# Gated cross-attention with a mixture-of-experts layer on one core: four half-group buffers for the gathered rows of the experts, and another order of the routed additions in the late tiles

**Profiler page.** How to read it: one execution, slowest core, us unless ns; L and a number is a source line. 1 busy time by engine, 2 the same in 40 slices (tenths; PEclk the granted TensorE clock), 3 DMA queues, 4 the chain that set the end, 5 groups by cost and what they waited for, 6 DMA issues and landing times.

```text
span 1290.7 us, 40530 instructions
## 1 busy us (share of the span) xinstructions
PE 1208.5 (94%) x15170; PEld 891.8 (69%) x15170; DVE 850.5 (66%) x1470; ACT 585.4 (45%) x1131; POOL 377.2 (29%) x454
## 2 busy tenths in 40 slices
PE   3878889999879999999999999999999999998998
PEld 2444445555357777778888888888888888876675
DVE  5879889999777799444555454444444444447887
ACT  3768778989787322233333333333333333322221
POOL 4557756666720000211110111111111101015652
PEclk9979889999989999999999999999999999999999
DMA  5665456555665131744221553116411142267674
GB/s 188 217 227 173 174 173 201 200 200 201 240 229 170 66 131 66 256 147 163 99 72 66 165 184 122 65 65 220 138 65 57 57 151 77 79 193 237 222 227 135
DMA packets 91601, 197.36 MB, mean 153 GB/s; under 512 B 12176, under 2 KB 12688, under 8 KB 91536
## 3 DMA queue, kind: packets, MB, share of 16 engines
q1 hardware_dynamic: 80816, 161.34, 36.3%
q0 software_dynamic: 10720, 35.14, 9.1%
HBM read 332.72 MB, written 64.49 MB: 308 GB/s over the span
## 4 chain that ended last, share of the span: by engine, by line
PE 75%; DVE 11%; issue 5%; DMA 3%; POOL 2%; ACT 1%; DVEq 1%; SPq 0%; ACTq 0%; POOLq 0%
PE PS L1649 42%; PE PS L1687 20%; DVE negm L999 5%; PE PS L1634 3%; PE PS L1469 3%; PE PS L1503 2%; DMA qB<-negT 2%; PE PS L1489 1%; DVE xn L985 1%; DVE wst L1028 1%; DVE rec L1012 1%; ACT x2n L870 1%; POOL whl L687 1%; PE PS L1511 1%; PE PS L1517 1%
## 5 line engine op out<-in xcount | busy, mean ns | idle before, releaser
L1649 PE MATMUL PS<-xT,wb 128*128 128x128 f16 (+1 forms) x4128 | 282.7, 230 | 8.2 <-issue 6.4
L1649 PE MATMUL PS<-uhl,wb 128*128 128x128 f16 (+1 forms) x4128 | 283.6, 229 | 1.2 <-DVE uhl L1253 1.2
L1649 PEld LDWEIGHTS PS<-xT,wb 128*128 128x128 f16 x4128 | 265.0, 98 | 19.4 <-issue 9.7
L1649 PEld LDWEIGHTS PS<-uhl,wb 128*128 128x128 f16 x4128 | 264.1, 98 | 13.2 <-DVE uhl L1253 1.4
L1687 PE MATMUL PS<-wb,ghl 128*128 128x512 f16 x1200 | 267.2, 379 | 0.0
L1687 PEld LDWEIGHTS PS<-wb,ghl 128*128 128x128 f16 x1200 | 116.0, 98 | 130.1
L914 ACT ACTIVATE sl<-PS,bb 128x128 f32<-128x128 f32 (+1 forms) x344 | 106.6, 387 | 193.6 <-PE PS L1649 184.3
L904 ACT ACTIVATE u<-PS,bb 128x128 f32<-128x128 f32 (+1 forms) x344 | 106.7, 387 | 176.0 <-PE PS L1649 170.1
L1260 DVE TENSOR_TENSOR g<-sl,u 128x512 f32<-128x512 f32 x102 | 70.3, 689 | 174.1 <-ACT sl L914 173.4
L738 POOL COPY ixr<-idx 128x2 int32 (+1 forms) x35 | 6.4, 183 | 599.2 <-PE PS L1634 599.2
L999 DVE TENSOR_REDUCE negm<-PS 128x8 f16<-128x1024 f32 x128 | 155.2, 1213 | 26.5 <-PE PS L1469 25.8
(11 more groups left out here) (156 smaller groups left out, 1436.3 us busy)
## 6 DMA issues: line engine op xcount, KB each, us to landing
wb<-wsc SPq DMA_DIRECT2D x219, 1024.0 KB
wst<-in_wall SPq DMA_DIRECT2D x32, 768.0 KB, 5.9
wsc<-whl SPq DMA_DIRECT2D x32, 768.0 KB, 4.3
ysl<-yb SPq DMA_DIRECT2D x43, 512.0 KB
bd<-in_bdown SPq DMA_DIRECT2D x74, 256.0 KB
X<-in_x SPq DMA_DIRECT2D x8, 1024.0 KB, 6.7
qB<-qT SPq DMA_DIRECT2D x32, 256.0 KB, 2.9
xnd<-xhl SPq DMA_DIRECT2D x32, 256.0 KB, 2.0
```

Source lines behind the costliest of these rows:

```text
L1649: ins = pe.matmul(bank_of(bank, t, m, kind), wb[:, j, l, k, w, m * P:(m + 1) * P], rhs(x, k)[:, ts], start=(n == 0), stop=(n == len(TERMS) ...
```

**Timings so far.**

| what | value |
|---|---|
| median of three executions | 1282.55 us (1279.67 to 1288.29) |
| the profiled execution, its own time | 1292.41 us |
| its span from first to last instruction | 1290.7 us |
| TensorE busy | 1208.5 us (94%) |
| VectorE busy | 850.5 us (66%) |
| GpSimd busy | 377.2 us (29%) |
| mean granted TensorE clock | 0.975 |
| chain that ended last | TensorE 75%, VectorE 11%, issue 5%, DMA 3% |
| busy in the stretch 1190 to 1220 us, of 30 us | TensorE 27.05, VectorE 25.66, granted clock 0.90 |
| busy in the stretch 1220 to 1250 us, of 30 us | TensorE 30.00, VectorE 25.81, granted clock 1.00 |

**Reference program.**

```python
# x (32,128,512), ctx (32,128,128); per batch: cross-attention (32 query heads, 8 key/value heads), then a mixture of experts
x = x + tanh(g_xattn) * attention(layernorm(x), ctx, ctx)
def moe(x):                       # 4096 tokens of 512; 7 routed experts, 2 per token; one shared expert
    gate = x @ Wr + br
    ids = top_k(gate + gate_bias, 2); probs = softmax of gate over the two chosen
    u = x @ Wup[e] + bup[e];  g = silu(u @ Wgate[e] + bgate[e]) * u;  eo = g @ Wdown[e] + bdown[e]
    out = sum over the two chosen of probs * eo
    su = x @ Wsu + bsu;  so = (silu(su @ Wsg + bsg) * su) @ Wsd + bsd
    return out + so
x = x + tanh(g_ffn) * moe(layernorm(x))
```

**Patch.** Four buffers for gathered pieces in place of two. The two new ones (`yh`) lie in the space that the weights of the routed experts (`wb`, buffer 0) hold until the last routed tile. Groups of four batches alternate between `yg` and `yh`; the gathers of piece m now wait for the additions of piece m-4. GpSimd's first two groups are gathered without any such wait. The order of the pieces in the late tiles changes:

| late tile | before | after |
|---|---|---|
| 0 | 0 | 0 |
| 1 | 1, 2, 3 | 1, 2 |
| 2 | 4, 5, 6 | 3, 4 |
| 3 | 7, 8 | 5, 6 |
| 4 | 9, 10 | 7, 8 |
| 5 | 11, 12 | 9, 10, 11 |
| 6 | 13, 14 | 12, 13, 14 |
| 7 | 15 | 15 |

VectorE's loop over late tiles 3 to 6 is written out instead of a loop with registers.

```diff
-        ixf = sb("ixf", [P, 4, 2], I32)
+        ixf = sb("ixf", [P, 8, 2], I32)
...
+        with ExitStack() as behind:
+            yh = sb("yh", [P, 4, 2, HID], F32, behind)
+        YG = [yg, yh]
         wb = sb("wb", [P, 2, 3, KT, 2, HID], F16)
...
-        yg_in = [sem(f"yg_in{j}") for j in range(2)]
+        yg_in = [[sem(f"yg_in{s}{j}") for j in range(2)] for s in range(2)]
...
-            def fetch(n):
+            def fetch(n, s, first):
 
                 for par in range(2):
-                    if not isinstance(n, int):
-
-                        g.wait_ge(added[par], 2 * n)
+                    at = 4 * s + 2 * par
+                    if not first:
+
+                        g.wait_ge(added[par], 2 * n - 2)
                         g.nop(nofuse=True)
-                    g.tensor_copy(ixf[:, 2 * par:2 * par + 2, :], pos[:, bass.ds(4 * n + 2 * par, 2), :]).then_inc(S["ix_ready"], 1)
+                    g.tensor_copy(ixf[:, at:at + 2, :], pos[:, bass.ds(4 * n + 2 * par, 2), :]).then_inc(S["ix_ready"], 1)
                     g.wait_ge(S["ix_ready"], SLOT_TILES + 2 * n + par + 1)
                     g.nop(nofuse=True)
                     for k in range(2):
                         for t in range(2):
-                            slot = 2 * par + t
-                            g.indirect_dma_start(out=yg[:, slot, k, :], out_offset=None, in_=ysl,
-                                                 in_offset=bass.IndirectOffsetOnAxis(ap=ixf[:, slot, k:k + 1], axis=0)).then_inc(yg_in[par], 16)
-            fetch(0)
-            with g.Fori(1, NB // 4) as n:
-                fetch(n)
+                            g.indirect_dma_start(out=YG[s][:, 2 * par + t, k, :], out_offset=None, in_=ysl,
+                                                 in_offset=bass.IndirectOffsetOnAxis(ap=ixf[:, at + t, k:k + 1], axis=0)).then_inc(yg_in[s][par], 16)
+            for s in range(2):
+                fetch(s, s, True)
+            with g.Fori(1, NB // 8) as m:
+                for s in range(2):
+                    fetch(2 * m + s, s, False)
...
-                                v.wait_ge(yg_in[par], 64 * (n + 1))
+                                v.wait_ge(yg_in[n % 2][par], 64 * (n // 2 + 1))
...
-                        v.scalar_tensor_tensor(out=res, in0=yg[:, slot, k, :], scalar=prb[:, k, bass.ds(b, 1)], in1=xv,
+                        v.scalar_tensor_tensor(out=res, in0=YG[n % 2][:, slot, k, :], scalar=prb[:, k, bass.ds(b, 1)], in1=xv,
                                                op0=ALU.mult, op1=ALU.add).then_inc(done, 1)
+            def add_pieces(pieces):
+
+                for m in pieces:
+                    add_routed(m // 2, m % 2)
+            PIECES = [[[], [], [0]], [[1], [], [2]], [[3], [], [4]], [[5], [], [6]], [[7], [], [8]],
+                      [[9], [10], [11]], [[12], [13], [14]]]
...
-                            v.wait_ge(yg_in[1], 64 * (n + 1))
+                            v.wait_ge(yg_in[n % 2][1], 64 * (n // 2 + 1))
...
-                if isinstance(late, int) and late == 1:
-                    add_routed(0, 1)
-                elif isinstance(late, int) and late == 2:
-                    add_routed(2, 0)
-                elif late is not None and not isinstance(late, int):
-                    add_routed(late, 1)
-                elif late is not None and following is None:
+                if late is not None and following is None:
                     routed_first(late)
+                elif late is not None:
+                    add_pieces(PIECES[late][0])
                 if following is not None:
                     split_u(i + 1, 1 - par, following)
...
-                if isinstance(late, int) and late == 1:
-                    add_routed(1, 0)
-                elif isinstance(late, int) and late == 2:
-                    add_routed(2, 1)
+                if late is not None and following is not None:
+                    add_pieces(PIECES[late][1])
                 down_out(i, par, kind, half)
...
-                    if isinstance(late, int) and late < 2:
-                        add_routed(late, late)
-                    else:
-                        add_routed(late + 1, 0)
+                    add_pieces(PIECES[late][2])
...
-            with v.Fori(SH_B0 // 2 + 2, N_TILES // 2) as h:
+            for h in range(SH_B0 // 2 + 2, N_TILES // 2):
                 for par in range(2):
                     tile(h, par, "late", "late", late=2 * h + par - SH_B0)
```

More of the change, by code:

```diff
@@ L1306, in routed_first @@
                         if k == 0 and t == 0:
-                            v.wait_ge(yg_in[1], 64 * (n + 1))
+                            v.wait_ge(yg_in[n % 2][1], 64 * (n // 2 + 1))
                         if k == 1:
                             v.wait_ge(S["cx"], 4 * n + 2 + t + 1)
-                        ins = v.scalar_tensor_tensor(out=X[:, b, :], in0=yg[:, 2 + t, k, :], scalar=prb[:, k, b:b + 1], in1=X[:, b, :],
+                        ins = v.scalar_tensor_tensor(out=X[:, b, :], in0=YG[n % 2][:, 2 + t, k, :], scalar=prb[:, k, b:b + 1], in1=X[:, b, :],
                                                      op0=ALU.mult, op1=ALU.add)
```

**Forecast.** TensorE was taken to set the pace in the late tiles; -9.6 us of stall given back plus 1.1 us at the tail made -8.5 us, from 1282.55 to 1274.0 us, range 1269.5 to 1280.5 us.

**Effect.** Change in run time: -0.39%.

Over 20 executions the changed kernel took 1278.83 us in the median (1274.34 to 1282.94); the kernel before took 1284.05 us over 20 executions (1278.21 to 1289.63). The ratio is 0.9961, with a 95% interval of 0.9948 to 0.9975. So the change makes the kernel faster by 0.39%: 5.0 us of 1284.05 us, with an interval of 3.2 to 6.7 us (the two medians lie 5.2 us apart). The forecast was 8.5 us, and 1274.0 us for the time.

A forecast was written before the change was run, and what follows sets the result against it.

The forecast's parts named there:

- What was lost before: TensorE's two long late turns, 23.84 and 18.84 us against 16.56 undisturbed, lose 9.6 us together, all expected back.
- the time that it started from: The kernel's time before the change, taken as 1282.55 us, from which 8.5 us were subtracted.
- What the rest of the loss was: In the long late turns, loss beyond the 4.85 us TensorE gap: matmuls at a granted clock of 0.90 after idling.
- That the stall would go: Late tiles 1 to 4 run like undisturbed tiles: the whole 9.6 us back, nothing below 16.56 us per tile.
- Why it would go: In the late tiles, piece 3 comes a good half tile later and its gathers no longer wait for piece 1.
- How much earlier the gathers go out: On GpSimd, the gathers of piece 3 go out about 3 us earlier.
- What the third piece costs: VectorE slips 0.7 us in late tile 5, covered by TensorE's margin, and 1.1 us in late 6, reaching the last tile.
- The way to the other side: Gathers crowd the DMA queues and third pieces stall the up layer in late 5 and 6; time ends near 1284 us.

**Why the prediction was wrong on the size, point by point.**

A turn is the time from TensorE's transposes in one tile to those in the next; late 0 to late 7 are the last eight tiles; a piece is four gathers on GpSimd and four additions on VectorE, and there are 16. The late part is the time from TensorE's turn of late 1 to the end. The kernel became faster by 5.0 us mainly because TensorE no longer stands in the turns of late 2 and 3, where two executions of the kernel before lost 5.6 and 9.6 us.

- **What was lost before: the step that failed.** The prediction read 9.6 us of loss from two long TensorE turns (23.84 and 18.84 us where 16.56 is undisturbed) and took them as what every execution loses. They came from one profiled execution, 1292.41 us where the median is 1284.05. A second trace of the same program lost 5.6 us (21.13 and 17.56 us). Piece 3 landed 4.0 us after its last issue there and at most 5.7 us in the first; TensorE's idle gap was 2.73 in place of 4.85 us, and the slower matmuls behind it took 7.08 in place of 7.67 us, where 5.24 is full pace. With 5.6 us for the term the sum is -5.6 + 0.5 = -5.1 us, and the timed difference is 5.0 us (3.2 to 6.7). The timings say the same by another way: the late part of a variant's trace and its timed difference from the kernel before together give the usual late part of the kernel before. From the changed kernel and five variants that is 122.8 to 124.5 us, a loss of 5.3 to 7.1 us and not 9.6. This is an estimate, as it takes one trace of each as usual for it; how the loss is spread over executions, and why a piece landed later in the first trace, was not traced.
- **Where the forecast time went wrong: the same step, and the time that it started from.** It was 1274.0 us, 4.8 us below the measured 1278.83. The stall that was taken too large gives 3.3 us of this, as the medians lie 5.2 us apart and not 8.5. The other 1.5 us is the median of three executions, 1282.55 us, where 20 gave 1284.05.
- **What the rest of the loss was: read wrong in part.** Of the 9.6 us, 4.85 us was the one long gap, and the prediction put the rest down to matmuls at a lower clock behind it. That holds for 2.4 us, in the same turn. In the next turn 1.6 us of the 2.3 us lost were short idle gaps inside the up layer, at a granted clock of 1.00, and their cause is not shown.
- **That the stall would go: right.** In the changed kernel the turns of late 1 to 5 take 16.55 us each. Its late part was 118.0 us, against 127.2 and 123.1 us in the two traces of before. This is the main cause of the measured gain. No turn came in below the undisturbed one, as forecast.
- **Why it would go: half right.** The prediction had both parts, the piece moved to a later place and the gathers that go out earlier, and it did not say how much each would bring alone. Neither alone brought a gain that can be measured: the new order with two buffers measured a ratio of 0.9989 (0.9961 to 1.0016), the four buffers with the old order 1.0011 (0.9992 to 1.0030), both together 0.9961 (0.9948 to 0.9975). The interval of the order alone overlaps that of both, but the traces part them: late parts of 122.6, 124.9 and 118.0 us. The cause beneath is GpSimd's pace: four gathers and a copy of indices cost it 6.4 us per piece, and three pieces in a TensorE turn of 16.55 us ask for one in 5.5 us. Two pieces per turn (8.3 us each) let GpSimd run ahead; four buffers store that lead, while with two buffers GpSimd stood 3.9 us for a free one in each such turn; the three-piece tiles at the end live off it. Without the lead they stall where they stand, in late 1 and 2 or in late 5 and 6. With the index copies taken away a piece cost GpSimd 5.2 us, and the old order with four buffers lost 0.2 us in place of 7.5. With half the bytes per gather and GpSimd near its old pace (6.3 us) it still lost 1.9 us, so the landing of the bytes sets the size of the stall beside the pace.
- **How much earlier the gathers go out: mis-sized, without effect.** The prediction said 3 us for piece 3. Counted from the turn of late 1, its last gather was issued by 18.6 us before and by 16.7 us after, so 1.9 us. The gathers no longer waited for a buffer, but several of them took longer (1.35 to 1.69 us in place of 0.95). VectorE asked for the piece 25.6 us after that point, where it asked after 19.7 us before: a third of a turn later and not the forecast half. The wait was gone all the same.
- **What the third piece costs: direction right, size half.** The prediction expected 1.1 us at the tail and none at the up layer. The tail is 35.24 in place of 34.72 us, 0.5 us more; with the three-piece tiles moved to late 3 and 4 it is 34.66 us again. The prediction had let VectorE enter late 6 with a slip of 0.7 us; its copy of the inputs there began 5.05 us into the turn, where it was 4.79 us before, so the slip was 0.3 us.
- **The way to the other side: not taken.** The prediction feared that gathers without pauses would crowd the DMA queues and that three pieces would stall late 5 and 6. The DMA engines were no fuller than before (busy for 0.77 of 1160 to 1200 us, against 0.74 and 0.79 in the two traces of the kernel before), and no piece of the changed kernel came late; its copy of the inputs for late 6 was in time by 0.4 us. With two buffers and the new order the stall did move there: 5.1 us were lost from the turn of late 6 on.

The clock's part is seen in these rows. Of the kernel before, two stretches at and behind the gap (columns: stretch, length, busy time of TensorE, its weight loads, VectorE, ScalarE, GpSimd, granted clock, DMA share, GB/s), then the same stretches of the changed kernel:

```profile
1186.00:1192.00 6.00, 1.15 (x9) 0.67 (x7) 4.15 (x7) 0.84 (x2) 2.18 (x4) 0.77 0.69 249
1191.00:1200.00 9.00, 8.65 (x54) 6.41 (x55) 7.36 (x14) 1.68 (x4) 5.54 (x7) 0.72 0.70 221
```

```profile
1186.00:1192.00 6.00, 6.00 (x38) 3.50 (x36) 4.86 (x9) 0.98 (x3) 4.31 (x6) 1.00 0.94 329
1191.00:1200.00 9.00, 9.00 (x83) 7.31 (x82) 7.03 (x12) 2.62 (x5) 6.70 (x8) 1.00 0.65 187
```

Both windows of the changed kernel have a granted clock of 1.00. Behind a gap of 4.85 us part of the matmuls ran at the lower level of 1.2 GHz (a mean of 0.72 of 2.4 GHz over 9 us), and the up layer took 7.67 in place of 5.24 us: 2.4 us of the 7.3 us that this turn lost came from the clock. The Trainium skill says in "TensorE: Matmul & The Clock Gate", section "HAM oscillation — how this bites in real kernels", that a wait for DMA between bursts of matmuls lets the clock drop, so that the next burst starts slow. The trace agrees: the clock was 0.72 behind the gap and 1.00 without it, and this turn lost half as much again as the gap's own length. The second trace of the kernel before gives 4.6 us lost for a gap of 2.73 us. Shorter gaps cost no clock here: with four buffers in the old order the up layer took 5.41 us behind a gap of 0.90 us, and with half rows 5.41 us behind 1.69 us.

**What to carry to other kernels.**

Before buffers are added between a producer and a consumer, compare the producer's time per item with the rate at which the consumer asks for it in its densest stretch. If the producer is the slower one there (6.4 against 5.5 us here), deeper buffers helped only together with an order that lets it build a lead first. With four buffers a shorter issue per item (5.2 us) did as much in the old order. A stall read from one profiled execution is the stall of that execution, and where its time lies above the median it need not be what others lose: look at a second trace before it goes into a sum.

**What the runs showed of the hardware that was not expected.**

- A gather of 256 KB occupied GpSimd for 0.95 us and another 0.30 us passed to the next one, and some took 1.35 to 1.69 us, for a reason that is not shown. Halving the bytes left this unchanged (0.95 and 0.30 us, with some at 1.35 and 1.46), so it does not go by the bytes.
- In the changed kernel a gather landed 3.9 us (into `yg`) and 4.4 us (into `yh`) after its issue in the median between 1160 and 1200 us, with the DMA engines 0.77 busy. The Trainium skill gives in "DMA: Bandwidth & Descriptors", section "Anatomy of one DMA — SWDGE (gpsimd) path", a fit by which 256 KB would take an estimated 2.0 + 0.6 = 2.6 us. This trace is 1.3 to 1.8 us above it, in a stretch with other transfers in flight. With half rows piece 6 landed 2.7 us after its last issue, where whole rows took 4.6 us.
- Executions differ ahead of the change as well. No edit touches the code that runs before the expert tiles, and the first of these began between 404.5 and 413.4 us in the eight traces, 410.15 and 413.39 us in the two of the kernel before. This is more than the whole effect of the change.
